# Four of fourteen blocks of targets summed from fetched rows in two passes of a graph layer, the fetches used four together

**Profiler page.** One profiled execution on the slowest core, in us unless ns is written; L12 is line 12 of the kernel. 1 busy time (PEld: TensorE's weight loads), 2 busy tenths in 40 slices (PEclk: granted clock), 3 DMA queues, 4 the chain that ended last, 5 costly groups with the idle time before them and its releaser, 6 DMA issues. The chain is left out here.

```text
span 3494.5 us, 49444 instructions
## 1 busy us (share of the span) xinstructions
PE 3317.0 (95%) x17901; PEld 1925.9 (55%) x17902; DVE 1260.3 (36%) x4635; ACT 726.4 (21%) x1487; POOL 304.4 (9%) x259
## 2 busy tenths in 40 slices
PE   7998999999989999999999999999999999938998
PEld 4474656566545555555555555555555555625775
DVE  7747777777711111111111111121211002633443
ACT  3445555555500000000000000000000000523333
POOL 3000000000000000000000000000000000364555
PEclk9997999999999999999999999999999999968999
DMA  7212323332389995444444447988889997435886
GB/s 205 66 47 82 145 90 150 156 139 92 154 322 280 321 329 168 157 156 156 143 154 148 149 152 248 322 284 286 286 280 308 304 303 249 153 128 167 199 204 141
DMA packets 220425, 683.53 MB, mean 196 GB/s; under 512 B 26015, under 2 KB 140435, under 8 KB 218242
## 3 DMA queue, kind: packets, MB, share of 16 engines
q1 hardware_dynamic: 156820, 597.56, 50.8%
q10 hardware_dynamic: 41454, 56.62, 5.7%
q0 software_dynamic: 22016, 27.58, 4.1%
HBM read 509.81 MB, written 182.92 MB: 198 GB/s over the span
## 5 line engine op out<-in xcount | busy, mean ns | idle before, releaser
L1537 PE MATMUL acc<-stage,split 128*128 128x448 f16 x5488 | 1045.7, 353 | 4.7 <-PEq L1488 4.7
L1537 PEld LDWEIGHTS acc<-stage,split 128*128 128x128 f16 x5488 | 537.6, 98 | 503.4 <-PEq L1488 4.9
L1537 PE MATMUL acc<-stage,other 128*128 128x448 f16 x4116 | 783.5, 352 | 0.0
L1241 PE MATMUL first_sum<-stage,other 128*128 128x448 f16 x2744 | 648.6, 354 | 0.2 <-ACT stage L1049 0.2
L1537 PEld LDWEIGHTS acc<-stage,other 128*128 128x128 f16 x4116 | 402.8, 98 | 377.0 <-issue 6.0
L1598 DVE TENSOR_TENSOR tmp<-acc,dinv_b 128x448 f32<-128x448 f32 x98 | 61.0, 622 | 1246.9 <-PE acc L1537 1246.9
L1049 ACT ACTIVATE stage<-group_ps 128x392 f16<-128x392 f32 x784 | 385.4, 497 | 295.9 <-PE group_ps L1230 292.6
L1095 DVE TENSOR_SCALAR place<-iota_col,rel 128x196 f16<-128x196 f16 x1568 | 348.8, 265 | 0.0
L1241 PEld LDWEIGHTS first_sum<-stage,other 128*128 128x128 f16 x2744 | 253.7, 98 | 139.1 <-issue 1.3
L1092 DVE TENSOR_TENSOR lanes<-iota_two,lane_two 128x256 f16<-128x256 f16 x784 | 225.1, 287 | 84.5 <-PE group_ps L1230 69.6
L1754 POOL IOTA ids<- 128x49 f32 x1 | 0.2, 172 | 2860.4 <-POOLq L1404 2860.4
(11 more groups left out here) (337 smaller groups left out, 2459.6 us busy)
## 6 DMA issues: line engine op xcount, KB each, us to landing
stage<-adj_d SPq DMA_DIRECT2D x490, 784.0 KB, 4.3
adj_d<-stage SPq DMA_DIRECT2D x14, 5488.0 KB, 17.7
row_d<-blank ACTq DMA_DIRECT2D x12, 3340.5 KB, 50.4
other<-pack_d SPq DMA_DIRECT2D x38, 898.0 KB, 4.9
slot_rows<-row_d SPq DMA_DIRECT2D x38, 393.0 KB, 5.4
rin<-root_d SPq DMA_DIRECT2D x28, 448.0 KB, 3.8
xnT_d<-other SPq DMA_DIRECT2D x14, 448.0 KB, 4.2
split<-root_d SPq DMA_DIRECT2D x14, 448.0 KB, 3.9
```

The lines of the kernel that those rows point to most:

```text
L1241: m = mm(acc[b][k][:, 0:WIN], other[:, h, half, k * P:(k + 1) * P], stage[b][:, h, :], start=(h == 0 and half == 0), stop=(h == TILES - 1 ...
L1537: m = nc.tensor.matmul(acc[b][k][:, :], src[:, h, part, k * P:(k + 1) * P], ring[:, i, r, :], start=(h == 0 and part == 0), stop=(h == TIL ...
```

**Timings so far.**

| what | value |
|---|---|
| time, median of 3 runs | 3493.51 us (3491.96 to 3496.16) |
| span of the profiled execution | 3494.5 us |
| PE (TensorE matmul) busy | 3317.0 us, 95% |
| PEld (TensorE weight load) busy | 1925.9 us, 55% |
| DVE (VectorE) busy | 1260.3 us, 36% |
| ACT (ScalarE) busy | 726.4 us, 21% |
| POOL (GpSimd) busy | 304.4 us, 9% |
| HBM read, written | 509.81 MB, 182.92 MB |

**Computes.**

```python
# N_NODES = 6250, 106250 edges (17 per node on average), K = 2 stacks, T = 3
def arma_conv(x, edge_src, edge_dst, init_w, w, root_w, b, num_layers=T):
    n = x.shape[0]
    deg = segment_sum(ones_like(edge_src), edge_dst, num_segments=n)
    dinv = where(deg > 0, deg ** (-0.5), 0.0)
    norm = dinv[edge_src] * dinv[edge_dst]
    root = einsum('nf,kfg->nkg', x, root_w)
    for t in range(num_layers):
        h = einsum('nf,kfg->nkg', x, init_w) if t == 0 else einsum('nkf,kfg->nkg', out, w)
        msg = h[edge_src] * norm[:, None, None]
        h = segment_sum(msg, edge_dst, num_segments=n)
        out = relu(h + root + b[None])
    return out.mean(axis=1)

xn = layernorm(x)
h = relu(arma_conv(xn, edge_index, ...))        # 2 stacks of 128 columns: sums 1, 2, 3
latent = relu(arma_conv(h, edge_index, ...))    # 2 stacks of 64 columns: sums 4, 5, 6
x = x + relu(latent @ fc1_w + fc1_b) @ fc2_w + fc2_b + linear_attention(xn)
x = x + mixture_of_experts(layernorm(x))        # 6 experts, the best 2 of each row
```

**Change tried.** In the passes t = 0 and 1 the targets of windows 0 to 3 are no longer summed by dense products. They are cut into 16 strips of 112 targets. The edges are sorted by target, so a strip's edges lie together; each strip gets 17 chunks of 128 edges. For a chunk, GpSimd fetches the 128 source rows (1 KB each: two parts of 256 float16 columns) from a table in HBM by an indirect DMA, into a ring of 8 buffers; VectorE makes a 128x112 one-hot of the targets, and TensorE adds four products (two blocks, two parts) of the fetched rows with that one-hot to the strip's sum. Each pass so has 272 chunks, and they stand in groups of four (BURST) behind a tile of the dense sum, one group about every 6.5 of the 490 dense tiles, from tile 28 on. At t = 0 the table is `fresh_d`, as before; for t = 1 it is `later_d`, which SyncE's queue stores pair by pair of windows as the rows of t = 0 are made. The front makes the lists of rows and targets. Besides, the front, the build and the five passes now stand in one block of instructions; at t = 0 and 1 ScalarE makes the high part of new rows (VectorE did); the second layer's root product is taken per tile of rows; the blanks of `row_d` are stored during the build; and `dinv_b` is loaded between t = 1 and t = 2. Where a strip has more edges than its chunks hold, a path with dense sums is taken instead (left out below). The passes t = 2 to 4 keep their 14 dense windows.

```diff
+BLOCKS = (2, 2, 1, 1, 1)
+LAST_PASS = len(BLOCKS) - 1
+UNITS = 4
+STRIP = 112
+STRIPS = WIN // STRIP
+STRIP_GROUPS = STRIP // G
+CHUNK = 17
+BURST = 4
+LISTED = UNITS * STRIPS * CHUNK
+TAKEN = (range(0, 3), range(3, SUB))
...
+class Course:
+
+    BEGIN, TAIL, LEAD, SETTLE, AFTER, APART = 28, 22, 10, 6, 8, 2
+
+    def __init__(self, windows):
+        self.tiles = windows * TILES
+        self.chunk_at = [self.BEGIN + c // BURST * BURST * (self.tiles - self.BEGIN - self.TAIL) // LISTED for c in range(LISTED)]
+        self.strip_end = [self.chunk_at[(s + 1) * CHUNK - 1] + 2 for s in range(UNITS * STRIPS)]
+        self.row_at = {}
+        for pair in range(UNITS // 2):
+            for u in range(SUB):
+                self.row_at[(pair, u)] = self.strip_end[pair * 2 * STRIPS + -(-(u + 1) * P // STRIP) - 1] + self.SETTLE
+        for n in range(windows):
+            for place, u in enumerate(TAKEN[n % 2]):
+                self.row_at[((n + UNITS) // 2, u)] = (n + 1) * TILES + self.AFTER + self.APART * place
+        self.row_order = sorted(self.row_at, key=lambda row: (self.row_at[row], row))
+        self.before_end = sum(x < self.tiles for x in self.row_at.values())
+
+    def chunks(self, x):
+        return [c for c, at in enumerate(self.chunk_at) if at == x]
+
+    def strips(self, x):
+        return [s for s, at in enumerate(self.strip_end) if at == x]
+
+    def rows(self, x):
+        return [(n, *row) for n, row in enumerate(self.row_order) if self.row_at[row] == x]
+
+    def rows_left(self):
+        return [(n, *row) for n, row in enumerate(self.row_order) if self.row_at[row] >= self.tiles]
+
+    def piece_after(self, x):
+        return x // PT + PIECES + 1
...
+                    pool.wait_ge(e_seg, 2)
+                    for h in range(2):
+                        for q in range(2):
+                            nc.gpsimd.indirect_dma_start(code_s[:, h * 2 + q, :], None, runs_d[:, :],
+                                                         bass.IndirectOffsetOnAxis(ap=run_row[:, h, q:q + 1], axis=0)).then_inc(e_listed, 16)
...
+                    def lists_split():
+                        dve.wait_ge(e_listed, 64)
+                        flat_s = code_s.rearrange("p b e -> p (b e)")
+                        t_s, l_s = (x.rearrange("p b e -> p (b e)").bitcast(I32) for x in (key_s, row_s))
+                        e.done(nc.vector.tensor_scalar(t_s, flat_s, 7, TILE_MASK, ALU.logical_shift_right, ALU.bitwise_and))
+                        e.then(nc.vector.tensor_scalar(l_s, flat_s, P - 1, None, ALU.bitwise_and))
+                        e.done(nc.vector.tensor_copy(l_s.bitcast(F32), l_s))
+                        e.done(nc.vector.tensor_copy(t_s.bitcast(F32), t_s))
+                        e.then(nc.vector.tensor_scalar(flat_s, flat_s, CODE, None, ALU.logical_shift_right))
+                        nc.vector.scalar_tensor_tensor(l_s.bitcast(F32), l_s.bitcast(F32), float(TILES), t_s.bitcast(F32), ALU.mult, ALU.add).then_inc(e_split, 1)
+                        dve.wait_ge(e_split, 1)
+                        for h in range(2):
+                            for q in range(2):
+                                nc.vector.tensor_scalar(key_s[:, h * 2 + q, :], code_s[:, h * 2 + q, :], strip_base[:, q:q + 1], None, ALU.subtract).then_inc(e_split, 1)
...
+                    if w < CHUNKS:
+                        sp.wait_ge(c_z, 1)
+                        flat = row_d.rearrange("r c -> (r c)").rearrange("(p n f x) -> p n f x", p=P, f=FOLD, x=BLANK)
+                        sp.dma_start(flat[:, w, :, :], blank.unsqueeze(1).broadcast_to([P, FOLD, BLANK])).then_inc(c_blank, 16)
...
+                def stored_at(pair):
+                    at = courses[0].piece_after(courses[0].row_at[(pair, SUB - 1)])
+                    return max(at, (ND - 1) * PIECES) if pair < UNITS // 2 else at
+
+                def pair_out(pair):
+                    if pair < UNITS // 2:
+                        sp.wait_ge(s_rows, pair + 1)
+                    else:
+                        sp.wait_ge(d_rows, pair - UNITS // 2 + 1)
+                    js = slice(pair * SUB, (pair + 1) * SUB)
+                    sp.dma_start(tables_d[1][:, js, :, :], other[:, js, :, :]).then_inc(t_rows, 16)
+
+                for t in range(2):
+                    for m in range(ND * PIECES):
+                        n, i = divmod(m, PIECES)
+                        M = t * ND * PIECES + m
+                        if M >= PIECES:
+                            sp.wait_ge(p_free, M - (PIECES - 1))
+                            sp.dma_start(ring[:, i, :, :].rearrange("p t n -> p (t n)"), adj_d[DENSE[n], :, i * PT * WIN:(i + 1) * PT * WIN]).then_inc(p_in[i], 16)
+                        if i == 1:
+                            dense_roots(t, n)
+                        for unit in range(UNITS):
+                            if m == (2 if unit == 0 else courses[t].piece_after(courses[t].strip_end[unit * STRIPS - 1])):
+                                unit_roots(t, unit)
+                        for pair in range(PAIRS):
+                            if M == stored_at(pair):
+                                pair_out(pair)
...
+            @block.gpsimd
+            def _(pool):
+                pool.wait_ge(z_rows, 16 * (PAIRS + 1))
+                pool.wait_ge(b_stored[1], 16 * (PAIRS + 1))
+                pool.wait_ge(s_tab, 2)
+                for t in range(2):
+                    if t == 1:
+                        pool.wait_ge(t_rows, 16 * PAIRS)
+                    for c in range(LISTED):
+                        g = t * LISTED + c
+                        if g >= RING:
+                            pool.wait_ge(s_used, g - (RING - 1))
+                            pool.wait_ge(s_row[g % RING], 16 * (g // RING))
+                        nc.gpsimd.indirect_dma_start(got[:, g % RING, :, :].rearrange("p s c -> p (s c)"), None, tables_d[t].rearrange("p j s c -> (p j) (s c)"),
+                                                     bass.IndirectOffsetOnAxis(ap=tab_row[:, c:c + 1], axis=0)).then_inc(s_row[g % RING], 16)
+                for r in range(RING):
+                    pool.wait_ge(s_row[r], 16 * (2 * LISTED // RING))
...
+                def row_high(t, n, pair, u):
+                    j, ps = pair * SUB + u, seat(t * TILES + n)
+                    width = BLOCKS[t + 1] * P
+                    act.wait_ge(q_pr, t * TILES + n + 1)
+                    m = nc.scalar.activation(side(t + 1)[:, j, 0, 0:width], ps[:, 0:width], ACT.Copy, scale=dinv[:, j:j + 1])
+                    if t == 1:
+                        m = nc.scalar.activation(root_two[:, j * P:(j + 1) * P], ps[:, D:D + P], ACT.Identity, bias=b_two)
+                    m.then_inc(q_hi, 1)
...
+                act.wait_ge(p_hid, PASSED)
+                for r in range(RING):
+                    act.wait_ge(s_row[r], 16 * (2 * LISTED // RING))
+                act.dma_start(dinv_b, dinv_d.rearrange("h (o p) -> o (h p)", o=1).broadcast_to([P, NP])).then_inc(b_in, 16)
...
+                def strip_finish(t, s):
+                    S, at = t * PARTED + s, s % STRIPS * STRIP
+                    one = hid_s[:, :, s % (2 * STRIPS) * STRIP:(s % (2 * STRIPS) + 1) * STRIP]
+                    ps = group_ps[S % 2][:, :].rearrange("p (k c) -> p k c", k=2)[:, :, 0:STRIP]
+                    if s % STRIPS == 0:
+                        dve.wait_ge(s_in, 32 * (t * UNITS + s // STRIPS + 1))
+                    dve.wait_ge(s_used, t * LISTED + (s + 1) * CHUNK)
+                    nc.vector.tensor_tensor(one, ps, dinv_s[:, at:at + STRIP].unsqueeze(1).broadcast_to([P, 2, STRIP]), ALU.mult).then_inc(s_ev, 1)
+                    dve.wait_ge(s_ev, S + 1)
+                    nc.vector.tensor_tensor(one, one, rin_s[:, :, at:at + STRIP], ALU.add).then_inc(s_v, 1)
+                    dve.wait_ge(s_v, S + 1)
+                    nc.vector.tensor_scalar(one, one, 0.0, None, ALU.max).then_inc(s_hid, 1)
+
+                def one_hot(t, c):
+                    g = t * LISTED + c
+                    if g == 0:
+                        dve.wait_ge(b_used, WINS * PER + RING // 2)
+                    if g >= HOTS:
+                        dve.wait_ge(s_used, g - (HOTS - 1))
+                    nc.vector.tensor_scalar(hot[:, g % HOTS, :], iota_col[:, 0:STRIP], tab_key[:, c:c + 1], None, ALU.is_equal).then_inc(s_hot, 1)
...
+                def tile_sums(t, b, h, i, r):
+                    for k in range(BLOCKS[t]):
+                        for part in range(2):
+                            m = mm(acc[b][k][:, 0:WIN], side(t)[:, h, part, k * P:(k + 1) * P], ring[:, i, r, :],
+                                   start=(h == 0 and part == 0), stop=(h == TILES - 1 and part == 1), skip_group_check=True)
+                    return m
...
+                def chunk(t, c):
+                    g = t * LISTED + c
+                    s, first = divmod(c, CHUNK)
+                    S = t * PARTED + s
```

(112 more changed lines are left out.)

653 lines of the change are left out of this document (432 added, 221 removed).

**Forecast.** Passes t = 0 and 1 were taken as bound by TensorE: -294 us of dense products removed, +141 us of chunk products and +30 us of waits and small terms gave -123 us, so 3371 us, range 3325 to 3450.

**Outcome.** The edit saved 5.1% of the run time.

| | before | after |
|---|---|---|
| time, median | 3494.6 us (3491.96 to 3496.16) | 3316.32 us (3311.35 to 3321.35) |
| ratio, 95% interval | | 0.9493 [0.9478, 0.9507] |
| span of the profiled execution | 3494.5 us | 3319.4 us |
| PE busy | 3317.0 us | 3131.1 us |
| POOL busy | 304.4 us | 834.1 us |

The account below looks back on a forecast made before the run.

Parts of the forecast that it names:

- the price of a chunk's product: Passes t = 0 and 1: 65 ns a product, a load hidden behind the product before; 2176 products add 141 us.
- the dense products: Passes t = 0 and 1: 1568 products of 448 columns removed at 0.1875 us each, -294 us, all on the path.
- the front: Stage before the passes: it gets longer and adds some 5 us.
- Waits at the groups of four: Passes t = 0 and 1: waits at the groups of four chunks add 5 us.
- The wait at the start of t = 1: GpSimd waits for the last pair's store (5.7 us), then fetches: about 15 us in which TensorE stands.
- GpSimd's pace: Passes t = 0 and 1: 272 fetches at 1.28 us take 348 us, less than a pass's roughly 435, so it keeps up.
- The way to a slower kernel: Fetches at the indirect store's 1.85 us: a pass takes 524 us instead of 515, kernel about 3540; slower had chance 0.07.
- The load of `dinv_b`: At t = 2: loaded beside that pass's tight stream, it adds some 5 us.

**Why the time fell by more than was predicted.**

The kernel took 3316.3 us against 3494.6 before. The prediction was 3371 us, with 3325 as the lower end; the direction was right and the gain of 178 us was half as large again as the 123 us forecast.

**The main cause of the gain.** Passes t = 0 and 1 are bound by TensorE, and the change takes 1568 products of 448 columns at 0.189 us (296.6 us) off its path and puts 2176 products of 112 columns at 0.049 us (107.4 us) on it. The difference, less 16.1 us of waits for fetched rows, is 173 us; the two passes became 177.2 us shorter, and all other stages together 2.0 us longer. About as much as the 4 us between 173 and 177 were waits of TensorE for VectorE's new rows in the two passes (2.8 and 1.8 us before, none after). Three runs bear this out. With two of the four windows made dense again the kernel took 3408.5 us, and the line through both runs meets zero windows 7 us above the kernel before: the rest of the change, taken together, gains nothing. With every product of a chunk made twice it took 3423.5 us, 49 ns for each product added. With half of the columns in each product, a product took 26 ns.

**The step that failed: the price of a chunk's product.** It was put at 65 ns, 141 us for all, as an estimate between a load hidden behind the product before it and 0.1 us for load and product one after the other. It is 49 ns, 107.4 us for all: the 112 columns at 2.4 GHz, the level that the granted clock of 1.00 stands for, are 46.7 ns, and the load of 128 fresh columns of weights does not show. That is 34 of the 55 us. The rows of before could have told it: a dense product of 448 columns took 0.189 us, about 2.5 ns above its 186.7 ns of columns, with fresh weights too.

The estimate leaned on 98 products of one column over 112-wide weights that came every 93 ns. They are from the first 25 us of the kernel before, and their loads were not like those of the passes (minimum, median and maximum of a load's ns; then the stretch's row with its granted clock, 1.00; then a load where the granted clock read 0.50):

```profile
L763 PEld LDWEIGHTS h_ps<-ones,below x98: 213/213/217, 13.2 to 22.2; 128*112 128x112 f16 x98
13.20:22.30 9.10, 9.10 (x100) 9.10 (x98) 8.56 (x28) 2.15 (x5) 0.00 (x0) 1.00 0.72 216
1019.35 0.15 PEld L1537 LDWEIGHTS acc<-stage,split 128*128 128x128 f16 x1 [0.23 <-issue]
```

In the passes a load lasts 98 ns, and 0.15 us at the low clock; in that stretch it lasted 213 ns. So that row was no price for the passes; why it was slow stays open, as its granted clock reads 1.00. The twelve float32 products of 128 columns, at 0.11 us each, were of another type.

**The rest of the 55 us** is made of small terms of both signs. Shorter than forecast: waits for fetched rows by 4 us, t = 2 by 2, the dense products by 3, the two passes by another 4; and t = 3, the build and t = 4, where nothing was forecast, by 6.5, 3.7 and 0.9. Longer: the front by 2, the last stage by 3. Another 3 us lie between the medians (178 us) and the two profiled executions (175 us).

The Trainium skill, in "TensorE: Matmul & The Clock Gate", section "Back-to-back issue gap", gives N/2.4 + 2.5 ns for the gap of one product of N columns, and about 81 ns for N = 128 in a stream of loads and products. By the first, 112 columns are estimated at 49.2 ns and 448 at 189.2, and the trace agrees with both (49 and 189); by the second, the chunks would cost clearly more than was measured, with a fresh load before each product, and the measurement decides here. The same section puts the floor of issue at about 25 ns for up to 64 columns; the run with 56 columns, at 26 ns, does not go below it.

**Waits at the groups of four: 5 us forecast, 4.0 found.** Apart from the start of t = 1, TensorE waited 0.8 us at t = 0 and 3.2 us at t = 1 for fetched rows. The grouping itself neither gains nor costs here: with the chunks one by one, 408 more changes between dense products and those of a chunk, the kernel took 3318.1 us, and four products still took 0.19 to 0.20 us between dense ones.

**The wait at the start of t = 1: right in mechanism and nearly in size.** 15 us were forecast; TensorE stood 10.01 us and 12.2 with the next three chunks, until the last pair's store had landed (7.4 us after its issue) and the first rows were fetched (2.9 us more). Its granted clock then read 0.50 until 1511.5 us, and 24 dense products took 6.61 us instead of 4.54: about 2 us more. With the first group behind tile 46 instead of 28 this wait fell to 0.7 us, and the clock stayed up.

**GpSimd's pace: right.** It was forecast that 272 fetches at 1.28 us (348 us) would keep up with a pass. A fetch took 1.26 us from one to the next, 343 us for 272, in passes of 447.1 and 485.8 us, and GpSimd stood 88.6 and 97.1 us waiting for TensorE to free a buffer. The way to a slower kernel, fetches at the 1.85 us of the indirect stores in the expert stage, did not come: those stores hold GpSimd 1.55 us each, the fetches 0.96. That way was also priced against passes of 515 us, which were stretches cut at round times; the passes took 546.0 and 564.1 us, so the 524 us it gave for a pass would still have been a gain.

**What the forecast left out: rows that land late.** The later waits at t = 1 are chunks whose fetch had been issued 8.2 to 11.7 us before, where the first fetches of the pass were used after 2.9 us. There were 31 such waits over 0.15 us in the changed kernel and the five runs on it, and all 31 fall where ScalarE's queue was loading the experts' weights, which the change moved from t = 2 to t = 1. They cost 3.2 us in the changed kernel. With half of the columns in each product they were 11.6 us; there 51 us were due and 38 came, and these 8.4 us more are most of the difference. With the first group of t = 1 behind tile 46 they were 9.1 us, 5.9 more, which took back about half of what the shorter wait at the start had gained. That the loads make the rows late fits every one of these waits, but no run moved the loads, so it is argued and not shown.

**The small terms outside the two passes.** The front grew by 7.2 us where 5 were forecast. The load of `dinv_b` was put at 5 us; it cost more than that. VectorE's first finish of a window in t = 2 waited until 1987.72 us for this load of 3136 KB, issued at 1972.37, and TensorE for VectorE:

```profile
1972.37 0.34 ACTq L1447 DMA_DIRECT2D stage<-dinv_d  x1
1987.72 0.62 DVE L1656 TENSOR_TENSOR stage<-first_sum,stage 128x448 f32<-128x448 f32 x1 [14.66 <-DMA stage<-dinv_d]
1989.60 0.79 PE L1958 MATMUL pj<-stage 128*128 128x128 f32 x2 [7.00 <-DVE stage L1663]
```

TensorE stood 7.0 us (6.3 to 6.7 in four of the other runs), and t = 2 grew by only 3.0 because 4.1 us of waits for VectorE's new rows, which the kernel before had there, are gone. The same waits were 4.5 us in t = 3 and are gone there too; that is most of the 6.5 us by which t = 3 became shorter, and beside t = 3 the kernel before loaded nothing but the counts. Which of the changes ended these waits was not tried, nor was the cause of the 3.7 us of the build.

**What to carry to other kernels.**

Price a product that streams few columns by the nearest rows of the same type and clock: take the dense stream's time per product, subtract its columns, and keep the remainder as the overhead; here that gives 49 ns for 112 columns. Before taking a row from another stretch of a kernel as a price, compare the duration of a weight load beside it with one in the stretch that is priced: 213 ns against 98 here said that the row did not fit, though the granted clock was the same. When work is moved from a bounding engine to fetches of another one, ask three things: whether the fetches' pace keeps up, what the first fetch of a pass has to wait for, and what else the DMA queues carry at that time. When the engine then waits, look up when the fetch that it waits for was issued: issued just before, it is the pace; issued 8 us before, it is the landing.

**What the runs showed of the hardware that was not expected.**

- Products of 56 columns with fresh 128-wide weights for each came every 26 ns, though the trace shows each weight load as 96 ns long: the loads overlap several deep, and their length in the profile is no price.
- Going back and forth between two kinds of products, with other operands and other banks, 544 times instead of 136 left the time where it was (3318.1 against 3316.3 us).
- An indirect DMA that fetched 128 rows of 1 KB held GpSimd as long (0.96 us) as one of 112 rows of 512 B did in the kernel before (0.98 us). Its rows could be used 2.9 us after the issue at the start of t = 1, and only 8.2 to 11.7 us after it in places where another queue was loading weights.
- In the 10.01 us in which TensorE stood still, from 1493.2 us on, the granted clock fell to 0.50, and it read so from 1497.8 to 1511.5 us; where TensorE waited only 0.7 us at this place it stayed at 1.00.
